# A one-hot built by fifteen comparisons with a per-partition scalar in place of two wide comparisons of two tensors

**Profiler page.** The page is one execution under the profiler, slowest core; times in us unless marked ns, Lnnn a source line. Parts: engine busy times, 40 slices in busy tenths (PEclk is TensorE's granted clock), DMA queues, the critical chain, the costliest instruction groups (busy, mean ns, idle before and its releaser), DMA issues.

```text
span 11525.5 us, 144036 instructions
## 1 busy us (share of the span) xinstructions
PE 7443.9 (65%) x41494; PEld 6087.0 (53%) x41494; DVE 4772.4 (41%) x10826; ACT 1489.8 (13%) x2477; POOL 8123.8 (70%) x7855
## 2 busy tenths in 40 slices
PE   6777777778888888788888883344444443333334
PEld 3555545557777777677777773333333333333333
DVE  5444444455555555544444555323323340010102
ACT  3111111121111111422222221100000000000000
POOL 0777777757777777477777770677777757777775
PEclk9666666668888888999999996555555555555555
DMA  6111212122222222455555552211111121111112
GB/s 232 55 56 55 56 54 56 55 63 73 76 76 76 76 75 72 135 175 175 177 177 180 174 179 74 63 49 49 49 49 49 49 54 52 52 52 52 52 52 63
DMA packets 676580, 991.42 MB, mean 86 GB/s; under 512 B 276236, under 2 KB 483916, under 8 KB 676270
## 3 DMA queue, kind: packets, MB, share of 16 engines
q0 software_dynamic: 251008, 515.91, 15.3%
q1 hardware_dynamic: 425344, 473.35, 13.9%
q10 hardware_dynamic: 144, 1.32, 0.0%
HBM read 749.61 MB, written 240.34 MB: 86 GB/s over the span
## 4 chain that ended last, share of the span: by engine, by line
POOL 48%; issue 20%; PE 17%; DVE 6%; DMA 5%; DVEq 1%; POOLq 1%; ACT 0%; ACTq 0%; SPq 0%
POOL WORK L593 46%; PE BANK L1629 6%; PE BANK L1485 5%; DMA WORK<-tab,IDX 4%; POOL cells L553 2%; PE BANK L1617 2%; DVE WORK L1254 2%; PE BANK L1607 1%; PE BANK L1599 1%; DVE A L1212 1%; DMA cells<-WORK,IDX 1%; PE BANK L1439 1%; PE BANK L1440 1%; DMA tab<-WORK 1%; DVE WORK L860 0%
## 5 line engine op out<-in xcount | busy, mean ns | idle before, releaser
L593 POOL DMA_INDIRECT WORK<-tab,IDX x6272 | 6400.1, 1020 | 2312.7 <-issue 2207.8
L1485 PE MATMUL BANK<-WORK 128*128 128x80 f32 x9408 | 2130.7, 420 | 2805.4 <-DMA WORK<-tab,IDX 2805.4
L1485 PEld LDWEIGHTS BANK<-WORK 128*128 128x128 f32 x9408 | 2017.3, 325 | 3047.4 <-issue 2379.0
L553 POOL DMA_INDIRECT cells<-WORK,IDX x1568 | 1666.2, 1063 | 546.1 <-issue 472.8
L970 DVE TENSOR_TENSOR A<-A,BANK 128x80 f32 x784 | 185.6, 237 | 2886.9 <-PE BANK L1485 2779.6
L1559 PEld LDWEIGHTS BANK<-WORK 128*128 128x128 f32 x6272 | 841.6, 210 | 490.0 <-DVE WORK L1153 325.4
L1559 PE MATMUL BANK<-WORK 128*128 128x80 f32 x6272 | 842.2, 293 | 244.0 <-DVE WORK L1153 242.6
L1629 PE MATMUL BANK<-A,WORK 128*128 128x129 f32 x4800 | 702.7, 308 | 266.4 <-DVE WORK L1254 266.4
L1629 PEld LDWEIGHTS BANK<-A,WORK 128*128 128x128 f32 x4800 | 665.0, 221 | 283.6 <-DVE WORK L1254 283.6
L1538 PE MATMUL BANK<-B2S,ONES 128*128 128x128 bf16 x3136 | 708.0, 226 | 0.0
L953 DVE TENSOR_TENSOR WORK<-IOB,DREL 128x640 f32<-128x640 bf16 x784 | 637.3, 818 | 31.5 <-issue 26.3
(11 more groups left out here) (211 smaller groups left out, 8906.0 us busy)
## 6 DMA issues: line engine op xcount, KB each, us to landing
A<-cells SPq DMA_DIRECT2D x160, 975.0 KB
WORK<-tab,IDX POOLq DMA_INDIRECT x6272, 2.5
A<-in_rbf SPq DMA_DIRECT2D x196, 512.0 KB
tab<-WORK SPq DMA_DIRECT2D x100, 512.0 KB, 2.6
cells<-WORK SPq DMA_DIRECT2D x50, 780.0 KB, 6.1
A<-drow_d SPq DMA_DIRECT2D x196, 160.0 KB
tab<-WORK SPq DMA_DIRECT2D x100, 256.0 KB, 2.3
cells<-WORK,IDX POOLq DMA_INDIRECT x1568
```

The source lines that it names most:

```text
L553: pool.indirect_dma_start(cells, bass.IndirectOffsetOnAxis(IDX[:, j // 2, c:c + 1], 0), ring2[:, j, t, :], None).then_inc(rows_out[j], 16)
L593: pool.indirect_dma_start(ring[:, j, t, :], None, tabs[p], bass.IndirectOffsetOnAxis(IDX[:, j // 2, c:c + 1], 0))\
L1485: last = mm(BANK[4 + j % 2][:, 0:W], ring[:, j, t, :], sel[:, j % 2, t, :], start=(t == 0), stop=(t == GT - 1))
```

**Starting point.**

| | before |
|---|---|
| time, median of 3 (lowest to highest) | 11531.68 us (11530.45 to 11557.65) |
| profiled execution: its own time / its span | 11527.42 us / 11525.5 us |
| busy over the span: TensorE, VectorE, ScalarE, GpSimd | 7443.9, 4772.4, 1489.8, 8123.8 us |
| stretch in which the one-hots are built | 4778.2 to 7081.0 us |
| from 5400 to 5700 us (300 us): TensorE, VectorE, GpSimd busy | 253.93, 149.00, 227.98 us |
| from 7000 to 7090 us (90 us): TensorE, VectorE, GpSimd busy | 58.13, 43.94, 2.84 us |
| GpSimd's scatters, idle before them for "issue" | 470.6 us in 1524 times |
| GpSimd's scatters, idle before them for the messages (L1285) | 45.7 us in 27 times |

**Task.**

```python
h = relu(layernorm(x))
Wxh = h @ Wl.T + bl
m   = silu((rbf @ W0.T) @ W0.T + b0) @ W2.T + b2     # rbf: 200000 x 128
msg = m * Wxh[src]
agg = segment_sum(msg, dst, 12500)                   # here dst and src change places, see below
x   = x + layernorm(h + agg) * gamma + beta
...
deg_out = zeros(N).at[src].add(1)                    # layer 4
```

**Modification.** For each of the 15 chunks of a unit, one `tensor_scalar` compares the 128 wanted keys with the chunk's column of keys, which is one number per partition. Before, one `tensor_tensor` compared 9 chunks at a time and another one 6, with both operands broadcast. The values written, their places and the one signal to TensorE for each half stay as they were.

```diff
                 v.wait_ge(cell_mm, 2 * cu + s + 3)
                 c0, c1 = (0, 9) if s == 0 else (9, 15)
-                v.tensor_tensor(match[s], wanted.unsqueeze(1).to_broadcast([P, c1 - c0, P]),
-                                cellb[:, k, c0:c1, FEAT + 1:FEAT + 2].to_broadcast([P, c1 - c0, P]), ALU.is_equal)\
-                 .then_inc(match_ok, 1)
+                for c in range(c0, c1):
+                    last = v.tensor_scalar(match[s][:, c - c0, :], wanted, cellb[:, k, c, FEAT + 1:FEAT + 2], None, ALU.is_equal)
+                last.then_inc(match_ok, 1)
```

**Effect.** The kernel now needs 0.64% more time.

| | before | after |
|---|---|---|
| time, median (lowest to highest) | 11539.95 us (11530.45 to 11557.65, 4 runs) | 11615.73 us (11609.8 to 11620.79, 4 runs) |
| ratio of the times, 95% interval | 1 | 1.0064 [1.0046, 1.0081] |
| profiled execution: its own time / its span | 11527.42 / 11525.5 us | 11619.18 / 11617.3 us |
| busy: TensorE, VectorE, ScalarE, GpSimd | 7443.9, 4772.4, 1489.8, 8123.8 us | 7436.8, 4906.2, 1489.6, 8016.1 us |
| first scatter to last scatter | 2186.4 us | 2256.5 us |

The kernel became 0.64% slower. The lower rows are worked out from start times on the timeline: a turn runs from one L1245 (VectorE's last step of `places`) of the first half to the next. Of the 92 us between the two spans 70 lie between the first and the last scatter and 18 in the stretch behind it; the rest lies outside the stage, 5 less ahead of it and 9 more behind it.

What follows compares the result with a forecast made beforehand. It took GpSimd's scatters to bound the stretch: two thirds of some 90 us of holds coming back, 60 us, less some 5 us lost in the last 20 units, gave -55 us, so 11,475 us, range 11,390 to 11,560.

Steps and rivals of the forecast that it cites:

- The last 20 units: End of the stage, when no scatter runs: the comparison lies on TensorE's path there and loses some 5 us.
- GpSimd bounds this stretch: First to last scatter: 1568 scatters, busy 1666.2 us plus 546.1 us idle, fill about 2,200 us; VectorE matters mainly through GpSimd.
- The hold of a comparison on the scatters: VectorE's wide comparisons stop GpSimd's scatters: 1.06 us on average against 0.97 undisturbed, 146 us lost over 1568.
- 90 to 100 us of the scatters' lost time: Share of the 146 us put on the changed comparisons; two thirds, 60 us, expected back as scatters slip between pieces.
- The price of the pieces: VectorE's fifteen pieces: 0.15 to 0.20 us each from start to start, 2.3 to 3.0 us against 2.31 a unit before.
- The way to be slower: Scatters gain nothing, fifteen instructions take 0.7 us more per unit, all showing for 160 units: 11,640 us; slower's chance 0.13.
- a cap on a larger gain: TensorE, 85% busy in this stretch, would only limit a gain larger than the one forecast.

**Why the prediction was wrong.**

The prediction was 55 us faster with a range that ended at 11,560 us; the kernel became 76 us slower.

**The main cause.** The fifteen comparisons take VectorE longer than the two wide ones: 1.76 us from start to start for the nine against 1.28, and 1.17 against 0.87 for the six, so 0.78 us more a unit (one comparison of nine chunks and one of six). The stage runs through its edges in 49 turns, in 7 spans of 7, and five turns of each span read back `cells`, four units a turn, while GpSimd scatters into `cells` in all of them. In the 35 turns that read cells VectorE and TensorE wait for each other in a loop, and a turn grew from 46.99 to 49.35 us, 83 us in all. The two turns of each span that read no cells gave back some of it, so that the scatters' stretch grew by 70 us. The last 20 units took up to 18 us more, where the prediction had 5, and for the other 140 it had nothing. With the wide comparisons kept and about the same time added behind them on VectorE (0.97 us a unit) the ratio was 1.0065, where the change gave 1.0064. TensorE's clock had no part in it: the sums that it made at half speed took 84 us over full speed before and 83 us after.

**"GpSimd bounds this stretch" failed.** This is the step that turned the sign. The prediction said that GpSimd's scatters set the pace of the whole stretch, so that VectorE's own time mattered only where it held GpSimd up. It rested on GpSimd's busy time plus the steady 0.30 us before each scatter, which fills the stretch. But that total counts the time for which GpSimd was held up, and it can be held up for free. In the middle turns of a span before the change a scatter took 1.09 to 1.10 us and its gap was 0.35 to 0.38 us, so 32 of them just filled a turn of 47 us; left alone they need 32 times 1.27, or 41. GpSimd was a follower with 6 us of slack a turn: the holds ate up about 4 of them, and it waited for messages in the rest. In the two turns that read no cells VectorE ran ahead (34.4 us for the last turn of a span) and GpSimd's backlog then held the next turn at 42 us. VectorE waited for scatters 26 times, for 155 us in all, and every one of these waits lies in those two turns. An engine that is nearly always busy across seven turns was the limit in two of them. The test was at hand in the trace: the length of a turn with cells against one without, beside 32 scatters at their undisturbed length. With the comparison cut in five wide pieces GpSimd was busy for 96 us less and the time stayed (ratio 0.9991 [0.9982, 1.0001]).

**The hold of a comparison on the scatters was right.** The prediction had a scatter stand still while a comparison runs, and slip in between the pieces. A scatter's mean fell from 1.063 to 0.993 us, and the longest from 2.04 to 1.53 us. A scatter does slip in between pieces: one that started 0.89 us into a row of nine took 1.02 us. Before, one that started 0.46 us into a wide comparison took 1.74 us. The Trainium skill, "SBUF — State Buffer", section "Terms", says that VectorE and GpSimd share a pair of ports under an exclusive lock held for the whole instruction; the scatter of 1.74 us before and the mean of 0.993 us after agree. The prediction put 90 to 100 us of the scatters' lost time on these comparisons and counted on 60 of them coming back. GpSimd's busy time fell by 110 us, and this was worth nothing in the turns that read cells.

**The price of the pieces was within its bounds, and its weight was wrong.** The prediction put 2.3 to 3.0 us on the fifteen; they took 2.93 us, near the upper end. The unit before was given as 2.31 us, from durations, but from start to start it held VectorE for 2.15 us, as the next instruction starts before the last one ends. The Trainium skill, "VectorE: DVE Perf Modes", section "The TRN2 errata — SBUF-src ops pay a fixed extra latency per instruction", says that an instruction on data in SBUF pays a fixed cost, so that many small tiles cost more than one large one, and advises tiles of at least 512 elements. The trace agrees: a column cost 1.28 us / 1152 = 1.1 ns in the wide comparison, 1.41 us / 1152 = 1.2 ns where it was cut in three, and 0.196 us / 128 = 1.5 ns in a piece (of another operation, `tensor_scalar`).

**The way to be slower was named and given too little chance.** The sentence on it had the scatters gaining nothing and 0.7 us more a unit showing in full, for 11,640 us, at a chance of 0.13. The kernel took 11,616 us. That is close, for another reason: the scatters gained, and in the turns that read cells nothing waited for them. The chain of work that ended last could have told: in the trace before, from 5440 to 5640 us, where cells are read, 33.9% of it is TensorE's sums and 10.7% VectorE's comparisons, and the scatters are not among the twelve largest parts (under 1.1%). From 5640 to 5716 us, where none are read, 55.9% is scatters. The prediction did not look at it.

**TensorE was more than a cap on a larger gain.** The prediction put it down as that, 85% busy. Its waits for VectorE, 2.36 and 1.56 us at two places of a turn, were part of the pace. Taking the nine pieces ahead of the indices of places on VectorE, which gives it no less to do, made the kernel 1.8% faster than the changed one, at ratio 0.9881 to the one before.

**What to carry to other kernels.**

That an engine is busy through a whole stage, with only its fixed gap between instructions, doesn't make it the limit: its instructions may be drawn out by waits that show as busy time, and a backlog can carry it through turns that another engine paces. Compare kinds of turns with the engine's undisturbed time for one turn, and follow the chain through one of each, before pricing a relief. Where two engines wait for each other in program order, the order of the short work can count for more than its form: here one swap of two calls was worth nearly three times what the form of the comparison cost.

**What the runs showed of the hardware.**

- A float32 comparison of 128 columns with a per-partition scalar goes out every 0.196 us, one after the other, though its own record says 0.28 us.
